# A fused block with two Mamba scans: decays in PSUM, B's rows broadcast through DRAM, GpSimd drives three groups

### What is the reference?

```python
x_dbl = xc @ W_xproj.T
dt = softplus(x_dbl[..., :RK] @ W_dt.T + b_dt)
Bm, Cm = x_dbl[..., RK:RK + NS], x_dbl[..., RK + NS:]
a = exp(dt[..., None] * -exp(A_log))
bx = dt[..., None] * Bm[:, :, None, :] * xc[..., None]
def step(h, inp):
    a_t, b_t, c_t = inp
    h = a_t * h + b_t
    return h, einsum('bdn,bn->bd', h, c_t)
_, ys = lax.scan(step, h0, (a, bx, Cm))          # time first
y = (ys + xc * D_par) * silu(z)
```

### What was edited?

The decays of a group go to two PSUM banks, banks 0-1 and 2-3 in turn, so those of group g wait for the scan of group g-2; VectorE writes the zeros at each state's first step. B is no longer split in the first scan: one fp32 matmul gives its 64 rows, VectorE copies them to SBUF, and an fp32 selector spreads group 0. In both scans the copied rows of B are stored to DRAM by DMA and loaded back, broadcast over the partitions, into the SBUF tiles of groups 1, 2 and 3, which GpSimd drives; ScalarE's copies of B fall away. In the first scan C's first rounding moves from ScalarE to VectorE. C has one pair of banks, so each of its spreads waits for the read before. In the second scan B's group 0 is still spread from the bf16 parts.

```diff
-POOL_GROUPS = (2, 3)
+POOL_GROUPS = (1, 2, 3)
...
+        b_rows = sb("b_rows", [64, L])
+        first_sel = sb("first_sel", [64, PER, P])
+        b_dram = {s: nc.dram_tensor(f"b_rows{s}", (r, L), F32, kind="Internal").ap() for s, r in ((0, CHUNKS * NS), (2, NS))}
-        decay = [sb(f"decay{k}", [P, PER, L]) for k in range(NCH)]
...
-        B_BANK, C_BANK = {0: 0, 1: 2, 2: 0, 3: 0}, {0: 4, 1: 2, 2: 4, 3: 2}
+        B_BANK, C_BANK, DECAY_BANK = 2, 4, (0, 2)
+        def decay(g):
+            return two_banks(DECAY_BANK[g % 2])
...
+        def share_b_sync(sp, s):
+            done = 16 * (1 + s // 2)
+            chunks = b_dram[s].shape[0] // NS
+            sp.wait_ge(MB["b_rows"], nth(s, "b_rows", 1))
+            sp.dma_start(b_dram[s], b_rows[0:chunks * NS, :]).then_inc(b_stored, 16)
+            sp.wait_ge(b_stored, done)
+            if s == 2:
+                for k in range(len(POOL_GROUPS)):
+                    sp.wait_ge(MB["pool_driven"], k + 1)
+            for g in POOL_GROUPS:
+                rows_of = b_dram[s].rearrange("(c n) t -> c n t", n=NS)[:, PER * g:PER * g + PER, :]
+                sp.dma_start(b_copy[g][:], rows_of.unsqueeze(1).to_broadcast([chunks, P // chunks, PER, L])).then_inc(b_loaded[g], 16)
...
         def drive_pool(pool, s, k):
-            pool.wait_ge(m["b_copied"], nth(s, "b_copied", k + 1))
+            pool.wait_ge(b_loaded[g], 16 * (1 + s // 2))
...
         def mamba_in_pe(pe, s):
-                for h in range(HALVES):
-                    pe.matmul(b_part(h), wparts[:, 0, h, :], u[:], start=True, stop=True).then_inc(m["b_ps"], 1)
+                pe.matmul(bank(MAMBA_BANK["parts"][0], 64), W["l0_wB"][:, 0:64], u[:], start=True, stop=True).then_inc(m["b_ps"], 1)
...
         def spread(pe, s, which, n, out):
+            if s == 0 and which == 0:
+                return pe.matmul(out, first_sel[:, n, :], b_rows[:], start=True, stop=True)
...
         def mamba_scan_pe(pe, s):      # the new order
+            pe.wait_ge(m["b_rows"], nth(s, "b_rows", 1))
...
+            spread_group(pe, s, 0, 0, B_BANK)
             if s == 0:
                 subtract_c_pe(pe, 0)
+            pe.wait_ge(const[f"diag{s}"], 1)
+            pe.matmul(bank(MAMBA_BANK["y"]), diag_D[s][:], u[:], start=True, stop=False)
             if s == 0:
                 subtract_c_pe(pe, 1)
+                pe.wait_ge(const["sel0"], 1)
                 pe.wait_ge(m["c_third"], 1)
+            spread_group(pe, s, 1, 0, C_BANK)
             if s == 0:
                 combine_pe(pe)
+            for g in range(NCH):
+                if g < NCH - 1:
+                    pe.wait_ge(m["read"], nth(s, "read", g + 1))
+                    spread_group(pe, s, 1, g + 1, C_BANK)
                 for half in range(2):
                     sum_states(pe, s, g, half)
...
         def decays_act(act, s, g):
+            if g < 2:
+                act.wait_ge(MB["zeroed"], nth(s, "zeroed", g + 1))
+            else:
+                act.wait_ge(MB["scanned"], nth(s, "scanned", g - 1))
...
         def mamba_scan_act(act, s):
-            decays_act(act, s, 1)
-            copy_b_act(act, s, 2)
-            decays_act(act, s, 2)
-            copy_b_act(act, s, 3)
-            decays_act(act, s, 3)
+            for g in range(1, NCH):
+                decays_act(act, s, g)
...
         def split_dve(dve):            # s = 2
             dve.wait_ge(m["parts_ps"], nth(2, "parts_ps", 1))
+            dve.tensor_copy(b_rows[0:NS], b[0:NS]).then_inc(m["b_rows"], 1)
             dve.tensor_copy(high, b).then_inc(m["high"], 1)
...
         def mamba_in_dve(dve, s):
+            dve.memset(decay(0)[:, :, 0:1], 0.0).then_inc(m["zeroed"], 1)
             if s == 0:
-                round_b_dve(dve, "b_ps", 0, "high")
-                round_b_dve(dve, "high_ps", 64, "second")
+                dve.wait_ge(m["b_ps"], 1)
+                dve.tensor_copy(b_rows[:], bank(MAMBA_BANK["parts"][0], 64)).then_inc(m["b_rows"], 1)
+                dve.wait_ge(m["parts_ps"], 1)
+                dve.tensor_copy(split[:], c_parts(0)).then_inc(m["c_high"], 1)
...
-                round_b_dve(dve, "second_ps", 96, "third")
...
         def mamba_scan_dve(dve, s):
+            dve.wait_ge(m["b_ready"], nth(s, "b_ready", 1))
+            dve.tensor_tensor(state[0], dtu[:].unsqueeze(1).to_broadcast([P, PER, L]), two_banks(B_BANK),
+                              ALU.mult).then_inc(m["driven"], 1)
+            dve.wait_ge(m["driven"], nth(s, "driven", 1))
+            dve.memset(decay(1)[:, :, 0:1], 0.0).then_inc(m["zeroed"], 1)
             for g in range(NCH):
+                if g > 0:
+                    dve.wait_ge(m["pool_driven"], nth(s, "pool_driven", g))
                 dve.wait_ge(m["decays"], nth(s, "decays", g + 1))
                 flat = state[g].rearrange("p j t -> p (j t)")
+                dve.tensor_tensor_scan(flat, decay(g).rearrange("p j t -> p (j t)"), flat, 0.0, ALU.mult,
                                        ALU.add).then_inc(m["scanned"], 1)
```

More of the change, by code:

```diff
@@ L126, in build @@
             sb(k, [P, L]) for k in ("u", "sz", "v_sb_dt", "abs_v", "e_v", "w_v", "ln_w", "line", "minus_dt", "dtu", "y2"))
-        split = sb("split", [P, 2, HALVES, L], BF16)
+        split = sb("split", [P, HALVES, L], BF16)
+        b_rows = sb("b_rows", [64, L])
+        first_sel = sb("first_sel", [64, PER, P])
+        b_dram = {s: nc.dram_tensor(f"b_rows{s}", (r, L), F32, kind="Internal").ap() for s, r in ((0, CHUNKS * NS), (2, NS))}
         left = sb("left", [P, L])
@@ L130, in build @@
         sel0 = sb("sel0", [P, NS // HALVES, P], BF16)
-        wparts = sb("wparts", [P, 2, HALVES, P])
+        wparts = sb("wparts", [P, HALVES, P])
         sel2 = sb("sel2", [P, 2 * NS, P], BF16)
-        decay = [sb(f"decay{k}", [P, PER, L]) for k in range(NCH)]
         state_all, read_all = sb("state_all", [P, NS, L]), sb("read_all", [P, NS, L])
@@ L180, in build @@
         se_h = sb("se_h", [4, 1])
-        SPLITS = {0: HALVES, 2: 1}
         def sems(prefix, names):
@@ L188, in build @@
         stored = sem("stored")
-        const = sems("const", ("zeros", "eps", "neg_half", "xs", "decay", "wconv0", "wdt0", "wparts", "sel0", "minus0", "minus", "wconv2", "sel2",
+        const = sems("const", ("zeros", "eps", "neg_half", "xs", "first_sel", "wconv0", "wdt0", "wparts", "sel0", "minus0", "minus", "wconv2", "sel2",
                                "side", "bias", "xpad", "push", "ones", "diag0", "diag2", "fc1_bias", "xsk", "bn"))
@@ L196, in build @@
         MB_COUNTS = {**{k: 1 for k in ("gates", "sz", "conv", "u", "dt_ps", "abs", "exp", "ln", "v", "w", "line", "rounded",
[L197 to L201, removed]
+                                       "dt", "dtu", "alog", "expA", "y2", "high", "left", "second", "third", "c_high", "c_second", "c_third",
+                                                       "b_ps", "parts_ps", "b_rows", "driven")}, "c_ps": 2, "zeroed": 2,
+                     "pool_driven": len(POOL_GROUPS), "b_ready": 1,
+                     **{k: NCH for k in ("c_ready", "decays", "scanned")}, "summed": 2 * NCH, "read": NCH + 1}
         MB = sems("mb", MB_COUNTS)
+        b_stored, b_loaded = sem("b_stored"), {g: sem(f"b_loaded{g}") for g in POOL_GROUPS}
         def nth(s, name, n):
@@ L210, in build @@
         AT = sems("at", ("pad", "shifted", "side", "qk_ps", "k", "q", "v_ps", "v", "vT_ps", "values", "scores_ps", "scores",
-                         "best", "neg", "above", "pushed", "exps", "logZ", "mlz", "floor", "clipped", "zeros", "ent_zero", "ent_rows", "weighted",
+                         "best", "neg", "above", "pushed", "exps", "logZ", "floor", "clipped", "zeros", "ent_rows", "weighted",
                          "ent_ps", "ent_sum", "ent_all", "gate_hid", "gate_ps", "gate_lin", "gate_exp", "tie",
@@ L214, in build @@
         x2_ready, l2_out, x3_ready = sem("x2_ready"), sem("l2_out"), sem("x3_ready")
-        SE = sems("se", ("raw", "off", "dot", "se1_ps", "h", "se2_ps", "w", "scale", "mul", "add"))
+        SE = sems("se", ("raw", "dot", "se1_ps", "h", "se2_ps", "w"))
         out_ready = sem("out_ready")
         GN_BANK = [7, 7, 7, 0]
-        MAMBA_BANK = {"conv": 2, "gates": 3, "dt": 7, "parts": (4, 5), "b_parts": (4, 6), "y": 6, "combined": 7}
-        B_BANK, C_BANK = {0: 0, 1: 2, 2: 0, 3: 0}, {0: 4, 1: 2, 2: 4, 3: 2}
-        B_ORDER = (0, 1, 2, 3)
+        MAMBA_BANK = {"conv": 2, "gates": 3, "dt": 7, "parts": (4, 5), "y": 6, "combined": 7}
+        B_BANK, C_BANK, DECAY_BANK = 2, 4, (0, 2)
         ORDER = [g * 4 + r for r in range(4) for g in range(2)]
@@ L230, in build @@
         peeled, replaced = ORDER[:PEELED], ORDER[PEELED:]
-        def b_part(h):
-            return bank(MAMBA_BANK["b_parts"][h])
+        def decay(g):
+            return two_banks(DECAY_BANK[g % 2])
         def c_part(h):
@@ L262, in _ @@
```

(112 more changed lines are left out.)

### What did one profiled run look like?

One profiled execution on the slowest core, in us unless ns is written; L12 is line 12 of the kernel. 1 busy time (PEld: TensorE's weight loads), 2 busy tenths in 40 slices (PEclk: granted clock), 3 DMA queues, 4 the chain that ended last, 5 costly groups with the idle time before them and its releaser, 6 DMA issues.

```text
span 156.9 us, 1628 instructions; the slowest of 8 cores (154.1 to 157.3 us)
## 1 busy us (share of the span) xinstructions
PE 122.4 (78%) x465; PEld 69.7 (44%) x465; DVE 105.5 (67%) x289; ACT 77.5 (49%) x177; POOL 36.2 (23%) x60
## 2 busy tenths in 40 slices
PE   6898964399977987976996598999989762798620
PEld 1315722287834246841222187345553441576400
DVE  2420388997846224899969999689515399999551
ACT  3053839607017713899999951322420589370000
POOL 1144000607999650000019000000001002350010
PEclk9999999556996599996559555599999969569996
DMA  4995000000000000000000000000000000000000
GB/s 122 235 310 145 0 0 0 4 0 0 2 0 2 0 2 0 0 0 0 4 0 0 0 2 0 0 2 2 4 0 0 0 0 0 0 0 0 0 0 17
DMA packets 761, 3.35 MB, mean 21 GB/s; under 512 B 112, under 2 KB 176, under 8 KB 624
## 3 DMA queue, kind: packets, MB, share of 16 engines
q1 hardware_dynamic: 752, 3.25, 7.6%
HBM read 3.19 MB, written 0.07 MB: 21 GB/s over the span
## 4 chain that ended last, share of the span: by engine, by line
PE 48%; DVE 23%; issue 14%; ACT 7%; POOL 2%; DMA 2%; DVEq 2%; POOLq 0%; ACTq 0%
PE psum L594 5%; PE psum L444 5%; PE psum L539 5%; PE psum L375 3%; DVE top L996 3%; DVE read_all L1031 3%; DVE state_all L952 3%; PE psum L549 3%; PE psum L530 3%; PE psum L585 3%; PE psum L432 2%; ACT decay L733 2%; PE psum L525 2%; PE psum L392 2%; DMA table_first<-in_first 2%
## 5 line engine op out<-in xcount | busy, mean ns | idle before, releaser
L952 DVE TENSOR_TENSOR_SCAN state_all<-decay,state_all 128x1024 f32<-128x1024 f32 x8 | 21.1, 2633 | 0.6 <-ACT decay L733 0.4
L375 PE MATMUL psum<-zeros 128*128 128x512 bf16 x53 | 19.8, 532 | 1.2 <-DVE zeros L1125 1.2
L444 PE MATMUL psum<-read_all,table_mid 128*128 128x256 f32 x64 | 18.0, 430 | 1.7 <-DVE read_all L959 1.7
L782 ACT ACTIVATE above<-attn,neg_top 128x256 bf16<-128x256 f32 x42 | 18.5, 508 | 0.0
L549 PE MATMUL psum<-above,push 128*128 128x256 bf16 x42 | 13.0, 348 | 5.7 <-ACT above L782 4.9
L280 POOL TENSOR_TENSOR state_all<-dtu,b_copy 128x1024 f32<-128x1024 f32 x4 | 9.5, 2386 | 32.4 <-ACT b_copy L738 32.4
L996 DVE MAX8 top<-psum 128x8 f32<-128x256 f32 x42 | 15.2, 422 | 1.7 <-PE psum L549 1.7
L444 PEld LDWEIGHTS psum<-read_all,table_mid 128*128 128x128 f32 x64 | 13.4, 222 | 4.4 <-DVE read_all L959 2.5
L274 POOL TENSOR_TENSOR gn_rs<-gn_var,neg_half 64x1 f32<-64x1 f32 x4 | 2.2, 553 | 52.8 <-DVE gn_var L885 52.8
L733 ACT ACTIVATE decay<-minus_dt,rate 128x255 f32<-128x255 f32 x32 | 13.5, 497 | 0.5 <-DVE minus_dt L933 0.5
L433 PE MATMUL psum<-split,sel 128*128 128x256 bf16 x32 | 6.8, 378 | 5.8 <-DVE state_all L946 3.9
(11 more groups left out here) (240 smaller groups left out, 217.1 us busy)
## 6 DMA issues: line engine op xcount, KB each, us to landing
table_late<-in_late SPq DMA_DIRECT2D x1, 1216.0 KB, 11.3
table_mid<-in_mid SPq DMA_DIRECT2D x1, 749.5 KB, 7.2
table_early<-in_early SPq DMA_DIRECT2D x1, 457.0 KB, 4.6
rows<-in_rows SPq DMA_DIRECT2D x1, 352.0 KB, 12.1
rows<-in_rows SPq DMA_DIRECT2D x1, 208.0 KB, 12.2
table_first<-in_first SPq DMA_DIRECT2D x1, 128.5 KB, 2.7
out<-out_sb SPq DMA_DIRECT2D x1, 64.0 KB, 2.0
```

What stands on the lines that cost most here:

```text
L375: pe.matmul(bank(k, P, 512), zeros[:, 0:P], zeros[:], start=True, stop=True)
L444: ins = pe.matmul(bank(MAMBA_BANK["y"]), W["ident"], read[g][:, j, :], start=False, stop=(g == NCH - 1 and j == PER - 1))
L782: act.activation(above[:, n % RING, :], attn[:, t, :], ACT.Relu, bias=neg_top[:, 1 + r, t:t + 1]).then_inc(AT["above"], 1)
L952: dve.tensor_tensor_scan(flat, decay[g][:].rearrange("p j t -> p (j t)"), flat, 0.0, ALU.mult, ALU.add).then_inc(m["scanned"], 1)
```

### What were the times without the change?

| | |
|---|---|
| device time, median of 3 runs | 159.40 us (159.38 to 160.01) |
| the profiled execution's own time | 159.27 us |
| its span on the page | 156.9 us (cores 154.1 to 157.3) |
| busy: PE, VectorE, ScalarE, GpSimd | 122.4, 105.5, 77.5, 36.2 us |
| VectorE scans (L952) | 8, 21.1 us, mean 2633 ns |
| GpSimd drives (L280) | 4, 9.5 us, mean 2386 ns |
| ScalarE copies of B (L738) | 4, 4.0 us, mean 1008 ns |
| ScalarE decays (L733) | 32, 13.5 us busy |

### What did the forecast say?

Both scans were taken as bound by VectorE's chain of drive, scan and read over four groups. 159.4 us less 4.3 (first scan) and 2.5 (second), plus 0.3 for waiting, gave 152.9 us, range 150.6 to 156.0.

### Did it help?

New time over old: 1.0235, so slower.

The changed kernel takes 163.43 us (median of 5 runs, 162.45 to 163.85) against 159.91 us for the kernel before (5 runs, 159.38 to 160.13): ratio 1.0235, 95% interval 1.0197 to 1.0273. The ratio leaves out runs in a slower state of the chip, so it is not the quotient of the two medians. The kernel is slower by 3.5 us, where 152.9 us was forecast. The profiled execution took 162.45 us, its span is 160.6 us (cores 153.9 to 160.6).

What follows compares the result with a forecast made beforehand.

Steps and rivals of the forecast that it cites:

- the price of the new path from B's rows through DRAM to the GpSimd drive: Both scans: B's rows copied, stored, loaded broadcast, then driven on GpSimd; 2 us for the store, 4 us for the first 512 KB.
- group 1's drive is then done before its scan asks: First scan: GpSimd's drive of group 1 ends before VectorE's scan needs it, so nothing was taken off for waiting.
- Later groups have slack of a microsecond or more: Groups after group 1: their GpSimd drives were expected ready a microsecond or more early, with no waiting counted.
- 2.2 were forecast: Second scan: 2.5 us gained from drive and unslowed scan less VectorE's copy of B's rows, with 0.3 us off for waiting.
- Every scan back to 2.3 us with the decays in PSUM: Both scans: VectorE's scans no longer slowed beside GpSimd drives; 0.9 us in the first scan, 1.8 us in the second.
- The rival named for a slower outcome: Slowing not from the scan's SBUF operand: GpSimd drives stretch VectorE scans by up to 1.8 us each; 163.4 us, chance 0.09.
- The gains of the first scan: First scan: earlier decays, group 1's drive off VectorE, unslowed scan and no wait for C's spread, 4.3 us in sum.
- the earlier start of the decays: First scan: without B's three-part subtraction, ScalarE's copy of C's second part and all behind it come about 1.0 us earlier.
- the drive gone from VectorE: First scan: group 1's drive leaves VectorE, saving 1.2 us.
- the scan unslowed: First scan: the scan of 3.22 us beside a GpSimd drive falls to 2.3 us, saving 0.9 us.
- the wait for C gone: First scan: the read that waited 1.15 us for C's spread no longer waits, as PE has less in front.

### Why was the prediction wrong, and where it was right?

**The main cause.** The changed kernel came out 3.5 us slower (163.43 against 159.91 us, where 152.9 us was forecast) because the three broadcast loads of B in the first scan ran on 4 of the 16 DMA engines. Their source had the four chunks as its outermost dimension. The DMA share stood at 0.26, the second and third 512 KB took 5.1 us each (103 GB/s), the first GpSimd drive started 9.6 us after the load's issue, and VectorE waited 7.6 us for drives (4.48 + 1.54 + 1.55, core 5). With each load cut by chunk and nothing else touched the kernel took 154.5 us, 8.9 us less and 5.4 us below the kernel before. With the second scan's loads cut in 124 and 4 partitions, which brought the share of 0.26 there too, the changed kernel took 171.8 us, 8.4 us more.

**The step that failed** is the price of the new path from B's rows through DRAM to the GpSimd drive: "From a landing of 4.6 us for 457 KB I estimate 2 us for the store and 4 us for the first 512 KB", and hence "group 1's drive is then done before its scan asks". The store was right (1.96 us). The load was priced from the load of a table of 128 partitions, beside which the DMA share stood at 0.88 to 1.07 (core 5, 2 to 7 us, kernel before), and the shape of this one, four chunks outermost, was not looked at. Measured were 9.6 us to the first drive instead of 4, and 5.1 us for each further load, which the sum did not price at all. "Later groups have slack of a microsecond or more" failed with it: they were waited for 1.54 and 1.55 us. The Trainium skill's page "DMA: Bandwidth & Descriptors" says in its section "Rules for kernel authors" that an outermost dimension smaller than 16 confines a DMA to at most that many engines; the share of 0.26 agrees.

**Even on all engines the load is slower than forecast.** Not 4 us but 5.7 us after the issue the first drive of the second scan started on core 5 (4.3 to 6.7 us on the eight cores), so VectorE waited 1.4 us for it (0 to 2.4 us) instead of 0.3. With the first scan's loads cut by chunk its first drive came 4.3 to 5.9 us after the issue. The second scan won 1.7 us (from the attention's result to the second product with the gate, median of the cores, 30.2 to 28.5) where 2.2 were forecast, drives and late loads taken together.

**Every scan back to 2.3 us with the decays in PSUM: right.** All eight on core 5 took 2.28 or 2.29 us. With the decays put back in SBUF, on top of the loads cut by chunk, scans beside GpSimd drives took 4.42 and 3.13 us and the kernel 161.1 instead of 154.5 us. The Trainium skill, "SBUF — State Buffer", section "Who interferes with whom", states that a VectorE instruction with two SBUF inputs contends with a GpSimd instruction that reads SBUF, and one with at most one SBUF input, outside the perf modes that use both ports, does not; both halves hold here (3.13 to 4.42 us against 2.29 us).

**The rival named for a slower outcome fell,** although its time of 163.4 us is the one measured. It said that the GpSimd drives would go on stretching scans, up to 1.8 us each; none was stretched. The agreement of the numbers is chance, and the rows of the scans tell the two stories apart.

**The gains of the first scan: right in sum, once the loads use all engines.** The forecast was 4.3 us for the earlier start of the decays, the drive gone from VectorE, the scan unslowed and the wait for C gone. With the loads cut by chunk the first scan's stretch, from the end of the block's input to the product with the gate, fell from 31.9 to 27.7 us in the median of the cores, by 4.1 us. All in all 6.5 us were forecast, and 5.4 us were there with the loads on all engines.

**The earlier start is not as even as its term.** The forecast counted 1.0 us because B's three-part subtraction disappears. From the end of the block's input to the first scan the median over the cores went from 12.95 to 12.19 us in the changed kernel and to 11.88 us with the loads cut by chunk. But on cores 6 and 7 it grew, to 14.1 us from 13.0 and 13.4. The eight fp32 matmuls that spread B's group 0 stand ahead of C's subtraction on PE, and the forecast gave them no price of their own:

```profile
19.56 1.99 PE L435 MATMUL psum<-b_rows,first_sel 64*128 64x256 f32 x8
18.63 3.78 PE L435 MATMUL psum<-b_rows,first_sel 64*128 64x256 f32 x8
```

The first row is core 5, at a granted clock of 1.00 from 20 to 22 us, the second core 7, at 0.50. Core 6 took 3.78 us too, although its record shows 1.00; why is not known. How the rest of the 4.1 us divides was not run.

### What carries over to other kernels?

Before pricing a DMA by its bytes, read the outermost dimension of both its access patterns: here four chunks outermost made 512 KB take 5.1 us, and cutting each load in four by chunk won 8.9 us although it adds nine issues. The mark of it in this profile is a DMA share that stands still at 0.26, about 4/16, while a load is waited for. Where GpSimd works beside VectorE, see whether both inputs of VectorE lie in SBUF: with the decays in PSUM the scans stayed at 2.29 us and the drives at 2.35 us, which was worth 6.6 us here. Compare a stretch over all cores before explaining it: the stretch behind the first scan took 2.9 us more on core 5 and the same in the median. And a rival can name the measured total for the wrong reason; the rows of the scans showed it.

### What did the runs show of the hardware that was not expected?

- Broadcast loads of 512 KB out of DRAM ran at 103 GB/s with a DMA share of 0.26, and at 377 to 426 GB/s with a share of about 1.0, in one and the same execution. That many partitions read one row again and again did not keep the second scan's loads from that rate.
- A load of 124 partitions, with one of 4 beside it, went as slowly as one with four chunks outermost: share 0.26, 5.1 to 6.1 us between drives. An uneven split of a tile cost three quarters of the DMA share here.
- With all engines the first of three queued loads was still usable only 5.7 us after its issue, though the bytes of one would take about 1.3 us at 400 GB/s, an estimate from the rates above.
- The slowing between VectorE and GpSimd goes both ways. With both scan inputs in SBUF a scan that started inside a drive took 4.10 us while the drive kept its 2.36 us, and a drive that started inside a scan took 3.06 us while the scan kept its 2.29 us. The reads beside drives, with one input in PSUM, stayed at 1.22 us.
